# FFN2 by Strassen's scheme of seven block products in a transformer layer on eight cores

### What does this kernel compute?

```python
x = x + attn(layernorm(x), W_qkv, W_out)        # 16 heads of 64, causal
h = relu(layernorm(x) @ w1 + b1)                # [2048,1024] @ [1024,4096]
x = x + h @ w2 + b2                             # [2048,4096] @ [4096,1024]
```

### Which lines change?

The tokens are taken in two groups of 1,024. In each, with A = h split in two by tokens and by hidden units, and B = W2 split in two by hidden units and by outputs, FFN2 is the seven products A11 B11, A12 B21, S2 T2, S3 T3, S1 T1, A22 T4, S4 B22, each of 512 tokens x 2,048 x 512, where S1 = A21 + A22, S2 = S1 - A11, S3 = A11 - A21, S4 = A12 - S2, and T1 = B12 - B11, T2 = B22 - T1, T3 = B22 - B12, T4 = B21 - T2. Every product runs over four banks (0 to 3 and 4 to 7 in turn); those that share a partial sum go on in the same banks, and 28 additions to the residual per group take the place of 16. VectorE makes the four T sums during the first group's FFN1, in eight steps, each with a load of 1 MB and a store of 1 MB; all of W2 is first cast to bf16 in DRAM. In FFN2 each product's block of B or T is streamed from DRAM in four loads of 512 KB, into one buffer of 2 MB. The S sums are made by VectorE in bf16. Each W1 tile now serves two tiles of h (th = 0 and 1): ScalarE evicts the first, VectorE the second.

```diff
-NG = S // TF
+NG = 2
+GC = TC // NG
...
+PHASES = ("B11", "B21", "T2", "T3", "T1", "T4", "B22")
+TSTEP = {4 + 2 * u: u for u in range(8)}
...
+def f1_count(n, th):
+
+    return n + 8 * th + 1 if n < 8 else 2 * n + th + 1
...
+        def quarter(name, off, n):
+
+
+            buf, base = {"a": (lnf_sb, 0), "c": (lnf_sb, 8192), "b": (hb_sb, 0),
+                         "d": (hb_sb, 8192), "e": (qe_sb, 0)}[name]
...
+            def t_load(u):
+
+
                 e.dma_start(
...
+                    AP(w2r_sb, u % 2 * 4096, [[8192, 128], [2048, 2], [1, 2048]]),
+                    AP(w2b_d, 2 * u * D, [[NWW * D, 128], [16 * D, 2], [1, 2 * D]]),
+                ).then_inc(t_in[u % 2], 16)
+
+            def t_store(u):
+                e.wait_ge(dve_tc, u + 1)
+                e.dma_start(
+                    AP(w2t_d, u * 1024, [[4 * 8192, 128], [8192, 4], [1, 1024]]),
+                    AP(qe_sb, u % 2 * 4096, [[8192, 128], [1024, 4], [1, 1024]]),
+                ).then_inc(t_out[u % 2], 16)
+
...
+            def w2_load(n):
+
+
+                p, q = n % 28 // 4, n % 4
+                if n >= 4:
+                    done, last = divmod(n - 4, 4)
+                    if last < 3:
+                        e.wait_ge(pe_w2, 3 * done + last + 1)
+                    else:
+                        e.wait_ge(pe_f2, 4 * done + 4)
+                what = PHASES[p]
+                if what[0] == "T":
+                    src = AP(w2t_d, (int(what[1]) - 1) * 8192 + q * 2048,
+                             [[4 * 8192, 128], [1, 2048]])
+                    dst = AP(w2r_sb, q * 2048, [[8192, 128], [1, 2048]])
+                else:
+                    src = AP(w2b_d, (16 * (what[1] == "2") + 4 * q) * D + 512 * (what[2] == "2"),
+                             [[NWW * D, 128], [D, 4], [1, 512]])
+                    dst = AP(w2r_sb, q * 2048, [[8192, 128], [512, 4], [1, 512]])
+                e.dma_start(dst, src).then_inc(w2_in[q], 16)
...
             e.wait_ge(pe_pv, NSTEP)
...
+            e.wait_ge(w2_scr, 16 * 56)
+            t_load(0)
+            t_load(1)
+            for u in range(8):
+                t_store(u)
+                if u < 6:
+                    t_load(u + 2)
+            for n in range(28 * NG):
+                if n == 8:
+                    e.wait_ge(t_out[0], 64)
+                    e.wait_ge(t_out[1], 64)
+                w2_load(n)
+                g, k = divmod(n, 28)
...
                 e.wait_ge(pe_s, W2STEP + 2 * i)
-                w2_rows(i // 2 * 2, 64 * (i % 2), 64)
+                w2_cast(24 + i // 2, 64 * (i % 2), 64)
...
+                e.wait_ge(pe_f1, f1_count(n - 8, 1))
+                w1_load(n)
+                if 12 <= n < 20:
+                    b2_add(n - 12)
...
+                if ww in (5, 6):
+                    ln2_transposes_late(ww - 1, ww - 1)
+            e.wait_ge(act_lnf, TC + 5)
+            for ww in range(4):
+                f1(ww, 1, 0, 256)
+                if ww < 2:
+                    ln2_transposes_late(6 + ww, 6 + ww)
+            e.wait_ge(act_lnf, TC + 7)
+            for ww in range(4):
+                f1(ww, 1, 256, 256)
+            for ww in range(4, 8):
+                f1(ww, 1)
+
...
+                for n in range(NWW * g + (0 if g else 8), NWW * (g + 1)):
+                    if n == NWW:
+                        e.wait_ge(act_lnf, TC + 15)
...
+                    f1(n, 0)
+                    f1(n, 1)
+                for p in range(7):
+                    what = "abaecdb"[p]
+                    base = 0 if p % 2 else 4
+                    if p == 1:
+                        e.wait_ge(act_h, NWW * (g + 1))
+                        e.wait_ge(dve_h1, NWW * (g + 1))
+                    if p == 2:
+                        e.wait_ge(dve_s2, 8 * (g + 1))
+                    if p == 3:
+                        e.wait_ge(dve_s3, 8 * (g + 1))
+                    if p == 4:
+                        e.wait_ge(dve_s1, 8 * (g + 1))
+                    if p == 6:
+                        e.wait_ge(dve_s4, 8 * (g + 1))
+                    if g == NG - 1 and p == 6:
+                        break
+                    for ww in range(16):
+                        if ww % 4 == 0:
+                            e.wait_ge(w2_in[ww // 4], 16 * (7 * g + p + 1))
+                        for i in range(4):
+                            mm = f2_matmul(base + i, what, ww, i, 0, 512,
+                                           ww == 0 and p in (0, 1, 3), ww == 15)
+                            if ww == 0 and p == 0 and g > 0:
...
+                            elif ww == 0 and p >= 2:
+                                at(mm, dve_y, 28 * g + 4 * (p - 2) + i + 1)
+                            if ww == 15:
+                                mm.then_inc(pe_f2)
+                        if ww % 4 == 3 and ww < 15:
+                            mm.then_inc(pe_w2)
...
+            def h_evict(n):
+
+                at(e.activation(
+                    h_ap(n % NWW, 0), bankap((f1_count(n, 0) - 1) % 4, TF), AF.Relu,
+                    bias=b1c_sb[:, n % NWW:n % NWW + 1]), pe_f1, f1_count(n, 0)
+                ).then_inc(act_h)
...
+            def h_evict(n):
...
+                at(e.tensor_scalar(
+                    h_ap(n % NWW, 1), bankap((f1_count(n, 1) - 1) % 4, TF),
+                    b1c_sb[:, n % NWW:n % NWW + 1], 0.0,
+                    op0=ALU.add, op1=ALU.max), pe_f1, f1_count(n, 1)).then_inc(dve_h1)
...
+            def t_step(u):
...
+                b11, b12, b21, b22 = block(0), block(512), block(2048), block(2560)
+                if u >= 2:
+                    e.wait_ge(t_out[u % 2], 16 * (u // 2))
+                at(e.tensor_sub(combo(1), b12, b11), t_in[u % 2], 16 * (u // 2 + 1))
+                e.tensor_sub(combo(3), b22, b12)
+                e.drain()
+                e.tensor_sub(combo(2), b22, combo(1))
+                e.drain()
+                e.tensor_sub(combo(4), b21, combo(2)).then_inc(dve_tc)
+
...
+            def s2(g):
+
+                e.wait_ge(pe_f2, 28 * g + 4)
+                e.drain()
+                for m in range(8):
+                    e.tensor_sub(
+                        quarter("a", 1024 * m, 1024), quarter("c", 1024 * m, 1024),
+                        quarter("a", 1024 * m, 1024)).then_inc(dve_s2)
...
+            def y_add(g, p):
+
+
+                c0, col = ((0, 0), (0, 0), (4, 0), (4, 512), (4, 512), (4, 0), (0, 512))[p]
+                base = 0 if p % 2 else 4
...
+                    at(e.tensor_add(
+                        x_sb[:, c, col:col + 512], bankap(base + i), x_sb[:, c, col:col + 512]
+                    ), pe_f2, 28 * g + 4 * p + i + 1).then_inc(dve_y)
...
+            for j in range(NWW):
+                h_evict(j)
+                if j in TSTEP:
+                    t_step(TSTEP[j])
+                if j == 20:
+                    for i in range(2):
+                        e.wait_ge(t_out[i], 64)
+                if j in LNSTAT:
+                    stats(LNSTAT[j], LNSTAT[j])
...
+                if j in SSTEP0:
+                    s3(0, SSTEP0[j][0])
+                    s1(SSTEP0[j][1])
+
+            for c in range(12, TC):
+                stats(c, c)
+            y_add(0, 0)
+            s2(0)
+            for c in range(12, TC):
+                ln2_normalize(c, 21)
+            y_add(0, 1)
+            s4(0)
+            for p in range(2, 7):
+                y_add(0, p)
```

More of the change, by code:

```diff
@@ L282, in build_program @@
         w1_in = [sem(f"w1_in{i}") for i in range(8)]
-        w2b_in = [sem(f"w2b_in{i}") for i in range(2)]
-        w2s_in = [sem(f"w2s_in{i}") for i in range(4)]
+        t_in = [sem(f"t_in{i}") for i in range(2)]
+        t_out = [sem(f"t_out{i}") for i in range(2)]
+        w2_in = [sem(f"w2_in{i}") for i in range(4)]
         b2_in, y_out = sem("b2_in"), sem("y_out")
@@ L341, in sync @@
[L341 to L352, removed]
@@ new lines, in y_store, with y_stores @@
+            def y_store(c, col, cols, done):
+                e.wait_ge(dve_y, done)
+                e.dma_start(
+                    AP(y_d, c * 128 * D + col, [[D, 128], [1, cols]]),
+                    x_sb[:, c, col:col + cols],
+                ).then_inc(y_out, 16)
+            def y_stores(g, p):
+                c0, col = {1: (0, 0), 4: (4, 512), 5: (4, 0), 6: (0, 512)}[p]
+                for i in range(4):
+                    y_store(GC * g + c0 + i, col, 512, 28 * g + 4 * p + i + 1)
@@ new lines, in sync @@
+            e.wait_ge(pe_pv, NSTEP)
+            e.wait_ge(w2_scr, 16 * 56)
[11 more added lines that the diff above has]
+                g, k = divmod(n, 28)
+                if k == 12:
+                    y_stores(g, 1)
+                if k == 24:
+                    y_stores(g, 4)
+                if g == 1 and k == 0:
+                    y_stores(0, 5)
+                if g == 1 and k == 3:
+                    y_stores(0, 6)
@@ L359, in sync @@
+            y_stores(1, 5)
```

(222 more changed lines are left out.)

104 lines of the change are left out of this document (27 added, 77 removed).

### What does the profiler show before the change?

The page is one execution under the profiler, slowest core; times in us unless marked ns, Lnnn a source line. Parts: engine busy times, 40 slices in busy tenths (PEclk is TensorE's granted clock), DMA queues, the critical chain, the costliest instruction groups (busy, mean ns, idle before and its releaser), DMA issues.

```text
span 813.2 us, 21385 instructions; the slowest of 8 cores (809.0 to 813.2 us)
## 1 busy us (share of the span) xinstructions
PE 787.6 (97%) x9403; PEld 412.6 (51%) x9403; DVE 351.3 (43%) x603; ACT 320.0 (39%) x405; POOL 164.2 (20%) x256
## 2 busy tenths in 40 slices
PE   4999999999999998899999999999999999999998
PEld 2455555555655665565544444444445444444445
DVE  5773346556465465647631146411175311244111
ACT  3664699999999999940200000100002000000000
POOL 1031022222222013104551013250032420121000
PEclk9999999999999999999999999999999999999999
DMA  8999434442433236589991149951099911498011
GB/s 257 313 148 125 51 39 46 53 45 36 52 43 41 55 43 87 114 193 191 151 142 39 39 79 153 139 97 39 32 131 150 141 39 39 71 150 117 27 39 40
DMA packets 42813, 76.98 MB, mean 95 GB/s; under 512 B 6240, under 2 KB 12640, under 8 KB 42080
## 3 DMA queue, kind: packets, MB, share of 16 engines
q0 software_dynamic: 33072, 49.37, 45.9%
q1 hardware_dynamic: 9648, 26.24, 10.1%
HBM read 116.03 MB, written 14.68 MB: 161 GB/s over the span
## 4 chain that ended last, share of the span: by engine, by line
PE 87%; ACT 5%; issue 3%; DVE 2%; DVEq 1%; DMA 1%; ACTq 0%; POOLq 0%
PE arena L818 26%; PE arena L793 26%; PE arena L565 10%; PE arena L653 7%; PE arena L625 6%; PE arena L520 4%; ACT p_sb L927 4%; PE arenab L489 2%; PE arena L542 2%; ACT lntm_sb L927 1%; PE arena L829 1%; DMA identb_sb<-identf 1%; PE arena L769 1%; PE arena L674 1%; DVE bst_sb L948 1%
## 5 line engine op out<-in xcount | busy, mean ns | idle before, releaser
L793 PE MATMUL arena<-lnf_sb,wstage 128*128 128x512 bf16 x992 | 216.7, 379 | 0.0
L927 ACT ACTIVATE p_sb<-arena 128x1024 bf16<-128x1024 f32 x192 | 177.4, 1027 | 3.2 <-PE arena L625 3.0
L793 PEld LDWEIGHTS arena<-lnf_sb,wstage 128*128 128x128 bf16 x992 | 96.4, 98 | 114.1
L369 POOL DMA_DIRECT2D wstage<-w x128 | 68.3, 533 | 338.1 <-PE arena L793 265.3
L1125 DVE TENSOR_SCALAR h_sb<-arena,b1c_sb 128x512 bf16<-128x512 f32 x128 | 94.9, 745 | 95.9 <-PE arena L793 93.3
L565 PE MATMUL arena<-lnf_sb,wstage 64*128 64x512 bf16 x896 | 132.3, 376 | 0.9 <-ACT v_all L860 0.7
L818 PE MATMUL arena<-lnf_sb,h_sb 128*128 128x512 bf16 x496 | 112.1, 379 | 0.0
L818 PE MATMUL arena<-w2hi_sb,h_sb 128*128 128x512 bf16 x496 | 112.1, 379 | 0.0
L625 PE MATMUL arena<-qpair,kpair 64*128 64x512 bf16 (+3 forms) x640 | 107.8, 349 | 4.2 <-ACT lntm_sb L927 1.7
L1139 DVE TENSOR_TENSOR x_sb<-arena,x_sb 128x512 f32<-128x512 f32 x31 | 21.4, 692 | 192.4 <-PE arena L818 192.4
L840 ACT ACTIVATE rsd_sb<-bag_sb,cst_sb 128x1 f32<-128x1 f32 (+2 forms) x21 | 6.2, 294 | 199.3 <-DVE bag_sb L951 194.4
(11 more groups left out here) (69 smaller groups left out, 559.9 us busy)
## 6 DMA issues: line engine op xcount, KB each, us to landing
wstage<-w POOLq DMA_DIRECT2D x128, 256.0 KB, 6.0
x_sb<-x SPq DMA_DIRECT2D x16, 512.0 KB, 20.4
y<-x_sb SPq DMA_DIRECT2D x31, 256.0 KB, 2.0
w2b<-w POOLq DMA_DIRECT2D x32, 128.0 KB, 3.9
w2hi_sb<-w2b SPq DMA_DIRECT2D x4, 1024.0 KB, 12.0
wstage<-wqk POOLq DMA_DIRECT2D x40, 64.0 KB, 3.6
wf_sb<-wv SPq DMA_DIRECT2D x4, 512.0 KB, 17.0
wout_sb<-wout POOLq DMA_DIRECT2D x4, 512.0 KB, 12.6
```

The costliest lines, as they stand in the source:

```text
L369: e.dma_start(wstage[:, n % 8, :], AP(w1_d, n % NWW * 128 * 1024, [[1024, 128], [1, 1024]]),).then_inc(w1_in[n % 8], 16)
L793: mm = e.matmul(bankap(ww % 4, TF), wstage[:, n % 8, dc * 128:dc * 128 + 128], lnf2_sb[:, g % 2, dc, :], start=(dc == 0), stop=(dc == DC - ...
L927: at(e.activation(p_ap(n, 0, [[512, 2], [1, w]]), AP(arena, 2 * (n % 2) * 512, [[AR, 128], [512, 2], [1, w]]), AF.Exp, scale=0.125), pe_s, ...
```

### How fast was the old version?

| | |
|---|---|
| time, median of 3 runs | 812.72 us (812.72 to 814.37) |
| span of the profiled execution, slowest core | 813.2 us |
| spans of the eight cores | 809.0 to 813.2 us |
| TensorE busy | 787.6 us, 97% of the span |
| VectorE, ScalarE, GpSimd busy | 351.3, 320.0, 164.2 us |
| DMA | 76.98 MB, mean 95 GB/s |
| chain that ended last, by engine | TensorE 87%, ScalarE 5%, issue 3%, VectorE 2% |

### Faster or slower?

The edit cost 1.7% of the run time.

The changed kernel took 828.32 us (median of 4 runs, 826.97 to 829.21); its ratio to the kernel before is 1.0174, 95% interval 1.0155 to 1.0194. That is 1.7% slower, 14 us by the ratio and 16 by the medians. The ratio is taken over executions in which no die ran at a lowered clock. The span of the profiled execution is 825.4 us, where the one before had 813.2.

What follows compares the result with a forecast made beforehand. The prediction took TensorE to be the bound where the change acts. From 812.7 us it took off 28 for FFN2 and added 10 for the first FFN1 and 2 for the start: 797 us, 785 to 809 in 8 cases of 10.

Steps and rivals of the forecast that it cites:

- Seven products of eight save 28 us: FFN2 on TensorE: 896 products of 512 columns instead of 1,024, 0.22 us each, saving about 28 us.
- In FFN2 a block product of 14 us hides additions, sums and streamed loads: FFN2: a 14 us block product against about 3 us of output additions and 6 of sums, so no wait.
- A sum step needs 10.5 us of DMA for 7 us of products: First FFN1: per step, 1 MB read and written at 3.6 us each, plus W1 tiles at 1.7 us each.
- Four banks and the tiles fetched ahead hide half of the 21 us, which leaves 10: First FFN1: six steps of 3.5 us excess DMA make 21 us; banks and prefetched tiles hide about half, adding 10.
- An operation of 1,024 columns takes 0.7 us, a step 3 us: VectorE's W2 sums: about 0.7 us per bf16 operation of 1,024 columns, four per step, about 3 us.
- 2 us for the longer start: Kernel start: expected to be longer, adding 2 us to the total.
- The other side: First FFN1: sums' transfers at half rate, 17 us steps, 60 us added less 15 hidden, about 830 us; slower given 0.07.

### Why was the prediction wrong?

The prediction was 797 us (785 to 809), faster; the kernel took 828.32 us, 1.7% slower than before. The main cause is the DMA traffic of the T sums in the first FFN1: eight loads and eight stores of 1 MB beside the W1 loads fill the DMA engines, VectorE waits 33.6 us for the loads with relu evictions behind them, and TensorE stands 21.8 us and then runs at half the clock for some 21 us. With the sums left out whole the kernel took 795.49 us, 2.1% faster than before; with only their eight stores left out it took 809.40 us.

- **Seven products of eight save 28 us.** Right. 64 instructions take 13.81 us, so 128 fewer are 27.6 us.
- **In FFN2 a block product of 14 us hides additions, sums and streamed loads.** Right for 12 of the 14 products. Two misses cost some 5 us each. The third product of the first group took 20.5 us from start to end, where the first, with as many transposes, took 15.6: VectorE normalized four tiles in 9.9 us instead of 3.3 while GpSimd added b2, the transposes waited 3.4 us, and the clock fell. The last product goes through all its W2 for the first 128 tokens at once, so it needs the last quarter of W2 at its start, and that part of the buffer is free only when the product before ends: 2.7 us of waits, then a low clock, 18.7 us in place of 14.
- **A sum step needs 10.5 us of DMA for 7 us of products.** Right: the sums end 11.0 us apart on average from the second step to the last (399.2 to 465.2 us). The traffic runs at 244 GB/s from 400 to 480 us with the DMA share at 0.99. The Trainium skill, page "DMA: Bandwidth & Descriptors", section "Issuing engines are not separate DMA queues", states that transfers started by GpSimd and SyncE run on the same 16 engines and interleave. The traces agree: with ScalarE making the evictions the two queues held 52.7% and 51.0% of the engines' time from 385 to 480 us. A load of the sums landed in 17.2 us in the changed kernel, in 10.6 with the stores left out and in 10.6 with the W1 loads left out (there on a core that kept its clock).
- **Four banks and the tiles fetched ahead hide half of the 21 us, which leaves 10.** This is the step that failed. The half had been worked out from no row, and it did not come about: the excess was 24 us by the measured 11.0, and TensorE waited 21.8 us in all (3.7 of them for the first step, which had no wait for a load). Its low clock after the waits, which the sum did not hold at all, took about 11 more: 33 us instead of 10. Banks and tiles fetched ahead can put a wait off once; here they hid little of a rate that stayed too low for eight steps. Nor do the evictions in VectorE's order explain it alone: with all of them on ScalarE FFN1 ran without a stall, yet the kernel took 822.81 us, as FFN2 then waited 19.1 us for W2 behind the sums' last transfers, and 11.4 us at the transposes that VectorE feeds (4.1 in the changed kernel). Taken out one after the other, the stores are the largest part: without them the kernel took 809.40 us; without any transfer but the first two loads, and the sums still made, 803.42 us. By the ratios (1.0174, 0.9930, 0.9883, 0.9788) the stores cost about 20 us, the later loads 4 and the sums themselves 8. In another order the parts may come out otherwise, as it is the whole traffic that fills the engines.
- **An operation of 1,024 columns takes 0.7 us, a step 3 us.** Right when VectorE is alone (0.69); the first step took 9.2 us, as GpSimd's additions of b2 run beside it and three of its four operations then take 2.8 us. With these additions left out the kernel took 821.79 us and that step 2.8 us, so they are worth some 6 us; this overlaps with the 8 us of the sums themselves. The Trainium skill, page "SBUF — State Buffer", section "Who interferes with whom", states that a VectorE instruction with two inputs in SBUF contends with a GpSimd instruction that reads SBUF. The traces agree: 2.84 us beside an addition of 2.35, 0.68 with the additions left out.
- **2 us for the longer start.** Wrong, and small: the first FFN1 product came 3.1 us earlier (358.5 us against 361.6). In that stretch the change takes eight loads of W2 into SBUF away; no run tested it.

The measured terms sum to the end, each miss measured against the same kernel without the sums or against an undisturbed product: 813.2 - 27.6 - 3.1 + 33.0 for the first FFN1, + 4.9 and 4.7 for the two products = 825.1 us, against a span of 825.4.

The other side was named (sums at half the rate, 830 us) and its time was met, but not its mechanism: the rate was as forecast.

### What carries over to other kernels?

Compare the rate at which a pipeline is fed with the rate at which it is used over the whole stretch; buffers hide a short burst, and of a lasting excess nearly all came out in the end here, also where the wait was moved to another engine. Add to each stall of TensorE the time at the low clock behind it, here half as much again (11 us behind 21.8). When work is made once and kept, count its transfers against those that already fill the DMA engines in that stretch: here seven products of eight were worth 27.6 us and the making of their operands took 31. Look also for a stretch where those engines are idle: from 361 to 380 us, with the sums' first two loads and eight W1 tiles already there, they were busy 1% of the time. Starting the sums earlier, or with more than two buffers, was not tried.

### What did the runs show of the hardware?

- In the first FFN1, after its four waits of 3.7 to 6.8 us, TensorE ran for 3.5 to 6 us at a granted clock of 0.50 (415 to 420.8 us behind the longest); after waits of 0.6 and 1.0 us it stayed at 1.00. There 21.8 us of waits brought some 11 us of slower products. In the last product waits of 0.49 and 2.23 us, with 1.02 us of products between them, brought the clock down too (0.50 from 811 to 813 us).
- With the W1 loads of the first group left out, two cores of one die ran at 0.81 of full speed from 420 to about 560 us, with TensorE busy all the time (78 products in 20 us, where a core of the other die made 92), and the other two of that die at 0.94 on average between 400 and 480 us. What sets it off was not found; this variant also multiplies other data, as it reads the first eight W1 tiles again. The Trainium skill, page "TensorE: Matmul & The Clock Gate", Part 1, states that a peak-current limit takes a whole die to 13/16 of the clock once a third core of it runs dense matmuls. The level agrees with 0.81. The rest does not: here the other two cores of the die were at 0.99 and 1.00 from 420 to 440 us with TensorE as busy, and the kernel before ran from 378 to 800 us on all eight cores at 1.00.
- Taking away the cause of one wait can lengthen the next: with the b2 additions left out, the waits of 3.7 us at the first sum step and of 3.4 us at the transposes went, the longest wait grew from 6.8 to 10.7 us, and the kernel gained some 6 us.
- A VectorE operation of 128 x 1,024 in bf16 with two inputs in SBUF took 0.69 us alone and 2.84 us beside a GpSimd addition of 128 x 1,024 in float32 that took 2.35 us.
- On eight cores at once, with the DMA engines full, each core moved 241 to 251 GB/s from 400 to 480 us of 1 MB bf16 transfers and casting W1 loads together, and with the W1 loads left out each moved 270 to 300 GB/s from 420 to 440 us.
